# Edge lists loaded as 96 rows and a rest, and a moments stage that works in place on table rows ending in a one

**Profiler page.** The page is one execution under the profiler, slowest core; times in us unless marked ns, Lnnn a source line. Parts: engine busy times, 40 slices in busy tenths (PEclk is TensorE's granted clock), DMA queues, the critical chain, the costliest instruction groups (busy, mean ns, idle before and its releaser), DMA issues. The chain is left out here.

```text
span 1589.3 us, 36764 instructions
## 1 busy us (share of the span) xinstructions
PE 1287.1 (81%) x8875; PEld 1173.2 (74%) x8875; DVE 1264.9 (80%) x4841; ACT 1111.9 (70%) x3108; POOL 704.1 (44%) x693
## 2 busy tenths in 40 slices
PE   0677677377777777877738888899999999999998
PEld 0555455367777777766627666799999999999997
DVE  5788888466766767766549999889999999999997
ACT  0565555377777777744529999868787888878887
POOL 5777777467777777777710000012212222221221
PEclk9855655588888888887759999999999999999999
DMA  3899988444444444433159999744444445445441
GB/s 85 293 328 320 306 307 308 133 130 136 136 134 133 139 132 136 134 115 113 68 223 355 348 342 345 283 145 170 181 177 176 172 177 185 167 181 177 176 173 55
DMA packets 187587, 309.82 MB, mean 195 GB/s; under 512 B 50796, under 2 KB 119118, under 8 KB 184572
## 3 DMA queue, kind: packets, MB, share of 16 engines
q1 hardware_dynamic: 152835, 239.29, 43.8%
q0 software_dynamic: 21952, 43.39, 9.0%
q10 hardware_dynamic: 12749, 26.56, 4.4%
HBM read 207.81 MB, written 106.36 MB: 198 GB/s over the span
## 5 line engine op out<-in xcount | busy, mean ns | idle before, releaser
L1552 POOL TENSOR_TENSOR hb_d<-F_d,c_bc 128x640 f32<-128x640 f32 (+1 forms) x79 | 121.6, 1539 | 645.3 <-DVE F_d L1667 645.3
L581 POOL DMA_INDIRECT xg_b<-x_by_slot,idx_b x196 | 187.5, 956 | 85.3 <-issue 63.3
L1612 ACT ACTIVATE aH_d<-psH_d,bn_shift,bn_scale 128x320 f32<-128x320 f32 x314 | 181.5, 613 | 60.7 <-ACT o_d L1635 37.7
L593 POOL DMA_INDIRECT y_e_by_node<-ye_b,pidx_b x196 | 195.6, 998 | 63.0 <-issue 61.5
L1470 PE MATMUL psO_d<-H_c 128*128 128x225 f32 (+1 forms) x782 | 171.2, 366 | 43.8 <-ACT H_c L1439 43.8
L581 POOL DMA_INDIRECT xg_a<-in_x,idx_a x180 | 178.2, 990 | 61.0 <-issue 48.5
L1470 PEld LDWEIGHTS psO_d<-H_c 128*128 128x128 f32 (+1 forms) x782 | 143.7, 191 | 71.1 <-ACT H_c L1439 69.7
L1593 PE MATMUL psO_d<-v,aH_d 128*128 128x128 f32 x1564 | 193.8, 279 | 1.1 <-ACT aH_d L1612 1.1
L1593 PEld LDWEIGHTS psO_d<-v,aH_d 128*128 128x128 f32 x1564 | 189.0, 191 | 1.6 <-issue 1.2
L1635 ACT ACTIVATE o_d<-v_d,nmr_d,r_d 128x128 f32<-128x128 f32 x391 | 159.3, 482 | 40.6 <-DVE nmr_d L1709 40.6
L1439 ACT ACTIVATE H_c<-H_c,h_s,h_r 128x128 f32<-128x128 f32 x391 | 158.6, 481 | 0.0
(11 more groups left out here) (236 smaller groups left out, 3749.5 us busy)
## 6 DMA issues: line engine op xcount, KB each, us to landing
y_e_by_node<-fill_ye SPq DMA_DIRECT2D x23, 1904.0 KB
F_c<-y_e_by_node SPq DMA_DIRECT2D x78, 560.0 KB, 4.5
F_d<-y_e_by_node SPq DMA_DIRECT2D x78, 560.0 KB, 3.8
xb_c<-in_x SPq DMA_DIRECT2D x78, 320.0 KB, 3.3
xb_d<-in_x SPq DMA_DIRECT2D x78, 320.0 KB, 2.8
out<-o_d ACTq DMA_DIRECT2D x78, 320.0 KB, 2.2
x_by_slot<-x_a SPq DMA_DIRECT2D x49, 256.0 KB, 3.3
x1r_b<-x_by_slot SPq DMA_DIRECT2D x49, 256.0 KB
```

The source lines that it names most:

```text
L581: pool.indirect_dma_start(rows[b][:, j, :], None, table, bass.IndirectOffsetOnAxis(ap=idx[b][:, j:j + 1], axis=0)).then_inc(gat[b], 16)
L593: pool.indirect_dma_start(table, bass.IndirectOffsetOnAxis(ap=idx[b][:, j:j + 1], axis=0), rows[b][:, j, :], None, bounds_check=top, oob_i ...
L1552: pool.tensor_tensor(hb[b][0:pr, 0:rr, :], Fd[b][0:pr, 0:rr, 0:D], bc(c2_bc[0:pr, :], pr, rr), ALU.add).then_inc(hb_done, 1)
L1612: act.activation(aH[b % 2][:, k, cols], psH[k][:, 0:w], ACT.Relu, bias=bn_shift[:, k:k + 1], scale=bn_scale[:, k:k + 1]).then_inc(a_done, 1)
```

**Timings so far.**

| what | before |
|---|---|
| median of three runs | 1588.4 us |
| the profiled execution's own time | 1591.06 us |
| its span | 1589.3 us |
| busy: TensorE, VectorE, ScalarE, GpSimd | 1287.1, 1264.9, 1111.9, 704.1 us |
| end of stage b and start of stage c | last scatter issued 805.57 us, first load 812.53 us |
| gathers of stage a on GpSimd (180) | 178.2 us busy, 61.0 us idle before them, of which 48.5 us issue |
| gathers of stage b (196) | 187.5 us busy, 85.3 us idle before them, 63.3 us issue |
| scatters of stage b (196) | 195.6 us busy, 63.0 us idle before them, 61.5 us issue |
| memory traffic from 860 to 1020 us | 55.17 MB, 345 GB/s, DMA engines 96% busy |

**Task.**

```python
# layer 0, graph part: mean over incoming edges, twice, with layer norms
x_t = scatter_mean(x0 @ W1 + b1, src, dst)          # most nodes have few edges or none
x1  = relu(layer_norm(x_t, g1, be1))
x2  = relu(layer_norm(x1 + scatter_mean(x1 @ W2 + b2, src, dst), g2, be2))
l0  = x2 @ Wo + bo + x0
h0  = layernorm(x0 + l0)                            # = layernorm(2 * x0 + y), y = x2 @ Wo + bo
# layer 1
e_aggr = segment_mean(edge_attr, dst)               # 96 columns
h  = concat([h0, e_aggr, u[batch]]) @ W1 + b1       # 50000 x 256
mu, var = mean(h, axis=0), mean((h - mu) ** 2, axis=0)   # over all nodes
h  = relu((h - mu) * rsqrt(var + eps) * gamma + beta)
out = layernorm(h0 + h @ W2 + b2)
```

**Change tried.** The edge lists are loaded by three transfers each: 96 rows of 256, row 97, and the rest. GpSimd's small constants are made before it waits for the source indices, not between the gathers of the first and the second group; the fill rows' constants come after the gathers. Table rows have 225 words, 224 and a one, so fill, scatter, and both later reads change: stage c reads whole rows of 225 into its tile and works in place there (sum, normalisation, products), without the copy of the edge part, and stage d reads 224 of each 225. Stage c has eight buffers, two rounds unrolled at its head, and x of its first twelve blocks is loaded at the end of stage b into tiles that stage d uses later.

```diff
--- before.py
+++ after.py
@@ -36,12 +36,12 @@
     return n + d, (b + d) % nb, f + (b + d) // nb
 
 
-def pipeline(eng, total, body, nb=NB, peel=1):
+def pipeline(eng, total, body, nb=NB, peel=1, head=1):
 
     loops = total // nb - peel
-    for n in range(nb):
+    for n in range(head * nb):
         body(unit(n, nb))
-    with eng.Fori(1, loops) as i:
+    with eng.Fori(head, loops) as i:
         for b in range(nb):
             body((i * nb + b, b, i + 1))
     for n in range(loops * nb, total):
@@ -80,6 +80,7 @@
     assert N <= 1 << 16 and 2 * TQ <= 256
     assert NT >= N and E < EP and TILES % 2 == 0
     YW = D + DE
+    FW = YW + 1
 
     BR = 5
     BLK = P * BR
@@ -97,7 +98,7 @@
     deg_s = nc.dram_tensor("degree_by_group", [GROUPS, 6, GE], bf16).ap()
     NO_EDGE = EP
     x1_slot = nc.dram_tensor("x1_by_slot", [EP + P, D], f32).ap()
-    ye_tab = nc.dram_tensor("y_e_by_node", [NT, YW], f32).ap()
+    ye_tab = nc.dram_tensor("y_e_by_node", [NT, FW], f32).ap()
 
     def bc(a, p, n):
 
@@ -155,9 +156,14 @@
 
             eng.sem_inc(turns, 1)
 
+        hb, vd, o = ([sb(f"{name}_d{b}", [P, BR, D]) for b in range(NB)] for name in ("hb", "v", "o"))
+        ahead = [*hb, *vd, *o]
+        AHEAD = len(ahead)
+        x_ahead = sem("c_x_loaded_in_advance")
+
         ye_filled = sem("ye_table_filled")
         fills = ExitStack()
-        fill_ye = fills.enter_context(nc.sbuf_tensor("fill_ye", [P, FILL_R, YW], f32))
+        fill_ye = fills.enter_context(nc.sbuf_tensor("fill_ye", [P, FILL_R, FW], f32))
         deg_parts = fills.enter_context(nc.sbuf_tensor("deg_parts", [TQ, 2, 2 * P], bf16))
         x1c = fills.enter_context(nc.sbuf_tensor("x1c", [P, D], f32))
 
@@ -273,8 +279,16 @@
 
             FULL = E // (2 * P)
             TAIL = E - FULL * 2 * P
+            EVEN = FULL // 16 * 16
             TAIL_ROW = FULL // 32 * 32
-            assert FULL == TQ - 1 and 0 < TAIL < 2 * P - 1
+            assert FULL == TQ - 1 and EVEN == FULL - 1 and TAIL_ROW <= EVEN and 0 < TAIL < 2 * P - 1
+            ROW = 2 * P
+
+            def load_edges(eng, to, frm, at, landed):
+
+                eng.dma_start(to[0:EVEN, :], rows(frm[at:EVEN * ROW + at])).then_inc(landed, 16)
+                eng.dma_start(to[EVEN:FULL, :], rows(frm[EVEN * ROW + at:FULL * ROW + at])).then_inc(landed, 16)
+                eng.dma_start(to[FULL:TQ, 0:TAIL - at], line(frm[FULL * ROW + at:E])).then_inc(landed, 16)
 
             def store_degrees(eng, k):
 
@@ -285,11 +299,9 @@
                 @block.sync
                 def _(sp):
                     sp.wait_ge(tails_ok, 2)
-                    sp.dma_start(dst_t[0:FULL, :], rows(dst[0:FULL * 2 * P])).then_inc(dst_in, 16)
-                    sp.dma_start(dst_t[FULL:TQ, 0:TAIL], line(dst[FULL * 2 * P:E])).then_inc(dst_in, 16)
+                    load_edges(sp, dst_t, dst, 0, dst_in)
                     sp.wait_ge(tails_ok, 3)
-                    sp.dma_start(nxt_t[0:FULL, :], rows(dst[1:FULL * 2 * P + 1])).then_inc(dst_in, 16)
-                    sp.dma_start(nxt_t[FULL:TQ, 0:TAIL - 1], line(dst[FULL * 2 * P + 1:E])).then_inc(dst_in, 16)
+                    load_edges(sp, nxt_t, dst, 1, dst_in)
                     sp.dma_start(be1_bc[:, :], bcast(be1)).then_inc(be1_in, 16)
                     with nc.allow_non_contiguous_dma(reason="small columns"):
                         for to, frm in first_weights:
@@ -322,6 +334,28 @@
                     pool.memset(tile_nxt[:, :, :], 1)
                     pool.memset(before_nxt[:, :, :], 1)
                     pool.memset(before_t[:, :, :], 0).then_inc(g_step, 1)
+                    pool.memset(part_is[:, :], 1.0).then_inc(g_step, 1)
+                    pool.wait_ge(g_step, PARTS_SET)
+                    pool.affine_select(out=part_is[:, :], in_=part_is[:, :], compare_op=ALU.is_ge, fill=0.0,
+                                       base=0, pattern=[[-2 * TG, 3]], channel_multiplier=1
+                                       ).then_inc(g_step, 1)
+                    pool.wait_ge(g_step, PARTS_CUT)
+                    pool.affine_select(out=part_is[:, :], in_=part_is[:, :], compare_op=ALU.is_ge, fill=0.0,
+                                       base=2 * TG - 1, pattern=[[2 * TG, 3]], channel_multiplier=-1
+                                       ).then_inc(g_step, 1)
+                    pool.memset(diff[:, :, P:P + 1], P / 2.0)
+                    pool.memset(row_sign[:, :], -1.0)
+                    pool.memset(row_half[:, :], 0.5).then_inc(g_step, 1)
+                    pool.wait_ge(g_step, HEADS_SET)
+                    pool.affine_select(out=diff[:, :, P], in_=diff[:, :, P], compare_op=ALU.not_equal,
+                                       fill=TQ * P - P / 2.0, base=-TQ, pattern=[[2 * P, 2]],
+                                       channel_multiplier=1).then_inc(g_step, 1)
+                    pool.affine_select(out=row_sign[:, :], in_=row_sign[:, :], compare_op=ALU.not_equal,
+                                       fill=0.0, base=-TQ, pattern=[[0, 1]], channel_multiplier=1)
+                    pool.affine_select(out=row_half[:, :], in_=row_half[:, :], compare_op=ALU.not_equal,
+                                       fill=1.0, base=-TQ, pattern=[[0, 1]], channel_multiplier=1
+                                       ).then_inc(g_step, 1)
+                    pool.memset(ones[:, :], 1.0)
                     pool.wait_ge(idx_ok, 1)
                     for b in range(NB):
                         for j in range(TG):
@@ -329,36 +363,13 @@
                             pool.indirect_dma_start(xg_a[b][:, j, :], None, x[:, :],
                                                     bass.IndirectOffsetOnAxis(ap=src_idx[:, at:at + 1], axis=0)
                                                     ).then_inc(gat_a[b], 16)
-                        if b == 0:
-                            pool.memset(part_is[:, :], 1.0).then_inc(g_step, 1)
...
-                            pool.memset(ones[:, :], 1.0)
-                            pool.memset(fill_ye[:, :, D:YW], 0.0)
+                    pool.memset(fill_ye[:, :, D:YW], 0.0)
+                    pool.memset(fill_ye[:, :, YW:FW], 1.0)
 
                 @block.scalar
                 def _(act):
                     act.wait_ge(tails_ok, 1)
-                    act.dma_start(src_t[0:FULL, :], rows(src[0:FULL * 2 * P])).then_inc(src_in, 16)
-                    act.dma_start(src_t[FULL:TQ, 0:TAIL], line(src[FULL * 2 * P:E])).then_inc(src_in, 16)
+                    load_edges(act, src_t, src, 0, src_in)
                     act.wait_ge(tails_ok, 4)
                     act.dma_start(prv_t[1:FULL, :], rows(dst[2 * P - 1:FULL * 2 * P - 1])).then_inc(dst_in, 16)
                     act.dma_start(prv_t[0:1, 1:2 * P], line(dst[0:2 * P - 1])).then_inc(dst_in, 16)
@@ -440,14 +451,14 @@
                     dve.memset(prv_t[TAIL_ROW:TQ, :], N)
                     dve.memset(prv_t[0:1, 0:1], -1).then_inc(tails_ok, 1)
 
-                    dve.wait_ge(src_in, 32)
+                    dve.wait_ge(src_in, 16 * 3)
                     dve.tensor_copy(src_f[:, :], src_t[:, :]).then_inc(src_f_ok, 1)
                     dve.wait_ge(pe_step, SRC_TURNED)
                     for j in range(2):
                         last = dve.tensor_copy(src_idx[:, j:TILES:2], ps_i[j][:, 0:TQ])
                     last.then_inc(idx_ok, 1)
 
-                    dve.wait_ge(dst_in, 16 * 7)
+                    dve.wait_ge(dst_in, 16 * 9)
                     dve.tensor_copy(dst_f[:, :], dst_t[:, :])
                     step(dve.tensor_tensor(again_p[:, :], dst_t[:, :], prv_t[:, :], ALU.is_equal))
                     dve.tensor_copy(same_u[:, :], again_p[:, :]).then_inc(same_ok, 1)
@@ -951,7 +962,7 @@
             v = tb("v", [P, TG, D])
             n2 = tb("n2", [P, TG, D])
             x2T = tb("x2T", [P, TG, P])
-            ye = tb("ye", [P, TG, YW])
+            ye = tb("ye", [P, TG, FW])
             em = tb("em", [P, TG, DE])
             psA, psE, psZ, psT, psX, psY = (ps(name)[0] for name in ("psA", "psE", "psZ", "psT", "psX", "psY"))
 
@@ -1013,6 +1024,9 @@
                     for n in range(3):
                         loads(*unit(n))
                     pipeline(sp, GROUPS, body, peel=3)
+                    for k in range(AHEAD):
+                        sp.dma_start(ahead[k][:, :, :], x[k * BLK:(k + 1) * BLK, :]
+                                     .rearrange("(p r) c -> p r c", r=BR)).then_inc(x_ahead, 16)
 
                 @block.gpsimd
                 def _(pool):
@@ -1170,6 +1184,8 @@
                 def _(dve):
                     dve.memset(aT[NB - 1][:, GE - 1:GE], 0.0)
                     dve.memset(e_gram[:, :], 0.0)
+                    for b in range(NB):
+                        dve.memset(ye[b][:, :, YW:FW], 1.0)
                     dve.memset(eT[NB - 1][:, GE - 1:GE], 0.0).then_inc(primed, 1)
                     dve.wait_ge(primed, 1)
 
@@ -1242,8 +1258,6 @@
         fills.close()
 
 
```

(69 more changed lines are left out.)

**Effect.** Faster: a run takes 1.1% less time than it did.

| what | before | after |
|---|---|---|
| median, runs of the same comparison | 1588.38 us | 1573.72 us (1572.09 to 1574.14) |
| ratio, 95% interval | | 0.9894 (0.9879 to 0.991) |
| the profiled execution's own time | 1591.06 us | 1574.14 us |
| its span | 1589.3 us | 1572.4 us |

The account below looks back on a forecast made before the run. The prediction took late lists and GpSimd's issuing, then ScalarE in stage c, as limits: 1588.4 - 6 (prologue) - 9 (stage c blocks) - 1 (its start) + 1 (stage d, odd addresses) = 1573.4, rounded up to 1574 us, between 1564 and 1585.

Parts of the forecast that it names:

- Transfers of 97 rows: Prologue: 97 rows seem spread badly over the DMA engines, 96 evenly; lists some 5 us earlier, within 6 us for the prologue.
- GpSimd's constants: Prologue: some 3.5 us of constants between GpSimd's fourth and fifth gather go into idle time, within the prologue's 6 us.
- What the prologue gives stays: Stages a and b: GpSimd's issuing sets their pace to 805 us, so the prologue's gain, taken as 6 us, is kept.
- ScalarE as the limit of stage c: Stage c: ScalarE, busy 39.46 of 40 us, is no limit without the edge copy; blocks 2.58 to about 2.46 us, 9 us.
- The DMA close behind: Stage c: DMA, 96% busy with nearly the same bytes, stands close behind ScalarE; x of twelve blocks moved to stage b helps.
- One us for stage d and odd addresses: Stage d reads five pieces per partition instead of one, and rows begin at odd addresses: 1 us lost.
- the feared 10%: Strongest counter-case: 900-byte rows at odd addresses make fill, scatter, stage c loads 10% slower; stage c pays 20 us, ending at 1593 us.
- The prologue term: Prologue: earlier edge lists and GpSimd's constants moved into idle time together give 6 us.
- stage c's, with its start and end: Stage c: 9 us over 79 blocks from dropping the edge copy, helped by early x, plus 1 us for a shorter start.

**Why the prediction was right in size and half wrong in its mechanism.**

**The main cause.** The kernel went from 1588.4 to 1573.7 us mainly because its edge lists arrive earlier. Loading the three lists as 97 rows again, in the otherwise changed kernel, gave 1582.7 us (a ratio to the kernel before of 0.9956 in place of 0.9894, or 9.8 us of the gain), and put the start of stage a's loop back to 42.42 us (42.44 before the change, 32.48 after). Between the two profiled executions, 16.9 us apart, the prologue makes 9.96 us, the sums of stage c 6.66 us and its end 1.25 us; the stretches between lost 1.2 us. In stage c the greater part, 3.6 us, is that VectorE runs fewer blocks in a loop. (The medians are 14.7 us apart, as the profiled execution of before was 2.7 us above its median.)

**Transfers of 97 rows: right, and worth more than said.** The prediction took lists some 5 us earlier, limited by a chain from the destinations, and 6 us for the whole prologue. The prologue gave 9.96 us. In the kernel before, from 8 to 12 us, the DMA engines were 7% busy at 25 GB/s, about one of sixteen. A list of 97 rows (99,328 bytes) takes 4.0 us at that rate, and three such lists (sources, destinations, destinations shifted by one), one behind the other, 12 us; that is an estimate from the rate. The destination lists were usable at 17.52 us and are now at 5.58, 11.9 us earlier; with two lists at 97 rows they were usable at 13.60 us, with three at 17.27. The mis-sized term is this one: the prediction gives no working for its 5 us, which is near the 4.0 us of one list, and did not add up the lists that wait behind each other. With the two destination lists alone at 97 rows the sources, at 96, still came 2.8 us late (6.87 us against 4.05), and stage a's loop 6.3 us. Of the 11.9 us some 2 us were lost again behind the lists: at 26.55 us VectorE had waited 1.46 us for the destinations in another arrangement (before_nxt), a wait that it did not have before the change. In two other runs with the same prologue it had none, and the loop began at 31.77 and 31.76 us.

**GpSimd's constants: right, but worth something only behind the earlier lists.** The prediction put 3.5 us of them into idle time. Put back between the gathers they delayed stage a's loop by 2.6 us (35.12 against 32.48 us, or 3.4 us against the earliest start that the changed prologue had in a run). But this came only on top of the lists: with the constants moved and the lists at 97 rows the loop started as late as before the change. Two chains end the prologue, VectorE's tables and GpSimd's gathers, and as long as the late lists hold VectorE's back, a quicker GpSimd gains nothing.

**"What the prologue gives stays": right, within the spread.** From the first gather of stage a's loop to the last scatter of stage b it took 763.1 us before and 763.7 us after. The same stretch varied from 760.1 to 767.7 us between kernels that don't differ in it, or only in when it starts.

**ScalarE as the limit of stage c: wrong.** ScalarE was 39.46 of 40 us busy, and the prediction said that without the copy a block would fall from 2.58 to 2.46 us and give 9 us. But a nearly full engine need not be the one that sets the pace. ScalarE needs 2.52 us a block with the copy, no more than VectorE, which took 2.53 us in the loop and 2.93 us where it turned, and looked less busy (37.74 of 40 us) because the gaps between its instructions count as idle. The trace of before shows it too: from 860 to 1020 us ScalarE waited 2.4 us for VectorE, and VectorE never for ScalarE. With the copy put back the looped blocks stayed at 2.53 us and the stage grew by 0.7 us, and its end by 1.6 us. The copy was nearly free; by these two figures its removal gave 2.3 us, most of it at the end of the stage, where VectorE waited 3.1 us for ScalarE with the copy (995 to 1010 us) and 1.3 us without it.

**The DMA close behind: wrong.** The share of 96% was no limit. With all stage c unrolled the transfers went at 371 GB/s in place of 354, and VectorE never waited for them; at which rate they would hold it up, no run shows. Loading all x in the stage (3.9 MB more, nothing in advance) kept every later step as long and cost 1.4 us in the first one, all that these runs show for the early x.

**What did speed up stage c: VectorE's program.** The prediction put the loop at nothing. A block takes VectorE 2.44 us where it is unrolled, 2.53 us in the loop, and some 0.4 us more where the loop turns (2.93 us in all before the change, 2.95 after). Before, 66 of 79 blocks were looped, six to a round; now 48, eight to a round. That makes 18 x 0.085 = 1.5 us, five turns less or 5 x 0.42 = 2.1 us, and 1.5 us from the first step (3.45 to 1.95 us), for which x is now there early; nearly all of the remaining 1.6 us are pauses in the middle of the old rounds, one of 0.35 and ten of 0.12 us. The new kernel has none, but it also has eight buffers in place of six and eight blocks to a round, and no run tells which of the differences removed them. Together these are the 6.66 us seen. Unrolling the whole stage took a further 6.46 us out of it, and the sum 48 x 0.085 + 5 x 0.42 + 0.3 for entry and exit is 6.5. (The ratio of the whole kernel showed 2.7 us of this: in the profiled execution the loop of a and b and stage d together took 4.2 us longer.)

**One us for stage d and odd addresses: not needed.** Stage d took 564.3 us after and 564.5 before, though its rows are now read in pieces; the rows of 900 bytes did not hold up stage c either, whose loads went at 354 GB/s against 345 before, so the feared 10% did not come.

**Why the number came out.** The terms missed in opposite directions. The prologue term was 4 us too small (6 against 9.96); stage c's, with its start and end, 2.7 us too large (10 against 6.66 + 1.25 - 0.66 = 7.25); the 1 us for stage d did not come; and the unchanged stretch of stages a and b took 0.55 us more. In sum the two traces lie 16.9 us apart where the prediction has 15, and the medians 14.7 us. That 1573.7 us stands next to the forecast of 1574 us was good luck in part.

**What to carry to other kernels.**

Look at the number of rows of every small transfer on the critical path, above all where the DMA share stands near one sixteenth while engines wait: move an awkward row into a transfer of its own. Take an engine's pace from the distance between the starts of two like instructions in the timeline, not from its share of busy time, and compare unrolled and looped rounds of the same work before blaming transfers. Where two chains end a stage, undo both parts one at a time before dividing the gain.

**What the runs showed of the hardware that was not expected.**

- A transfer of 97 rows of 1 KB moved at 25 to 26 GB/s, and two of them delayed a list of 96 rows that was loaded beside them: it was usable at 6.87 in place of 4.05 us.
- The loop cost VectorE 0.42 us a turn, and each block in it 0.085 us, both visible as a gap in front of one instruction, marked "issue" or not marked at all. The Trainium skill, in "Advanced Engine Details and Errata", section "Control Flow Timing", gives about 51 ns for a branch and 108 ns for a compare and branch; the turn seen here is longer than their sum, and no run shows what fills the rest.
- DMA engines shown as 96% busy at 345 GB/s and 98% at 354 GB/s moved 371 GB/s when the consumer was quicker: such a share alone does not show that they are at their limit.
